# A gated feed-forward with layer norm on one core: the normalisation of a chunk placed one chunk further ahead

## The edit

All statistics of a chunk move one chunk further ahead, against the gated part. On ScalarE the root of chunk c + 2 and the square of chunk c + 3 follow the three gelus of chunk c. On VectorE the reciprocal of chunk c + 1 is cut into two halves of 256 columns, one ahead of the first multiply and one behind the second, the centring is that of chunk c + 3, and epsilon is added for chunk c + 2 after the third multiply. There are three centred buffers instead of two. On TensorE the mean is that of chunk c + 3, and the variance of chunk c + 2 stands after the third pair of matmuls up. The first two means no longer wait for the loads. The loops are unrolled, the ninth round of statistics is gone, GpSimd no longer settles its waits by hand, and in layer 0 the preparation of the next layer's tables stands after the second norm instead of the first.

```diff
-        centred = [sb(f"centred{n}", [P, BANK]) for n in range(2)]
+        centred = [sb(f"centred{n}", [P, BANK]) for n in range(3)]
...
-                def norm(n, u):
-
-                    pool.wait_ge(rstd_done, n + 1)
-                    settle(pool, held)
-
-                    if not isinstance(n, int):
-                        pool.wait_ge(up_done, (n - 1) * 3)
-                        settle(pool, held)
-                    pool.tensor_tensor(normed[u][:], centred[u][:], rstd[:], ALU.mult).then_inc(normed_done, 1)
-
-                norm(0, 0)
-                if tables:
-                    tables.prepare(pool, layer + 1)
-                with pool.Fori(0, CHUNKS // 2) as cc:
-                    for u in range(2):
-                        norm(cc * 2 + u + 1, 1 - u)
+                for n in range(CHUNKS):
+                    pool.wait_ge(rstd_done, 2 * n + 2)
+                    if n >= 2:
+                        pool.wait_ge(up_done, 3 * (n - 1))
+                    pool.tensor_tensor(normed[n % 2][:], centred[n % 3][:], rstd[:], ALU.mult).then_inc(normed_done, 1)
+                    if n == 1 and tables:
+                        tables.prepare(pool, layer + 1)
...
+                pe.wait_ge(ready, 1)
+                mean(0)
+                mean(1)
                 pe.wait_ge(loaded, 64)
-                pe.wait_ge(ready, 1)
-
                 for k in range(2):
                     for j in range(3):
                         mm = pe.matmul(g.ps[0:SIZES[j], 7, 3 * k + j:3 * k + j + 1], w1[:, unit_cols(k, j)], cols[:, 1:2],
                                        start=True, stop=True)
                 mm.then_inc(shift_mm, 1)
+                var(0)
+                mean(2)
+                var(1)
                 pe.wait_ge(folded, 1)
-                mean(0, 0)
-                var(0)
-                mean(1, 1)
-                with pe.Fori(0, CHUNKS // 2) as cc:
-                    for u in range(2):
-                        c = cc * 2 + u
-                        var(c + 1)
-                        up(c, u, 0)
-                        up(c, u, 1)
-                        mean(c + 2, (c + 2) % CHUNKS)
-                        down(c, u, 0)
-                        up(c, u, 2)
-                        down(c, u, 1)
-                        down(c, u, 2)
+                for c in range(CHUNKS):
+                    up(c, 0)
+                    up(c, 1)
+                    if c + 3 < CHUNKS:
+                        mean(c + 3)
+                    down(c, 0)
+                    up(c, 2)
+                    if c + 2 < CHUNKS:
+                        var(c + 2)
+                    down(c, 1)
+                    down(c, 2)
...
-                square(0, 0)
+                square(0)
                 root(0)
-                square(1, 1)
+                square(1)
+                root(1)
+                square(2)
                 if tables:
                     tables.round_up(act, layer + 1)
-                with act.Fori(0, CHUNKS // 2) as cc:
-                    for u in range(2):
-                        c = cc * 2 + u
-                        root(c + 1)
-                        gate(c, u, 0)
-                        gate(c, u, 1)
-                        gate(c, u, 2)
-                        square(c + 2, u)
+                for c in range(CHUNKS):
+                    gate(c, 0)
+                    gate(c, 1)
+                    gate(c, 2)
+                    if c + 2 < CHUNKS:
+                        root(c + 2)
+                    if c + 3 < CHUNKS:
+                        square(c + 3)
...
+                def invert(n, half):
+                    dve.wait_ge(std_done, n + 1)
+                    if n >= 1 and half == 0:
+                        dve.wait_ge(normed_done, n)
+                    part = slice(half * BANK // 2, (half + 1) * BANK // 2)
+                    dve.reciprocal(rstd[:, part], std[:, part]).then_inc(rstd_done, 1)
...
+                centre(0)
+                centre(1)
                 dve.wait_ge(loaded, 64)
-
                 dve.tensor_scalar(w1_scaled[:], w1[:], cols[:, 0:1], None, ALU.mult)
+                add_eps(0)
...
-                centre(0, 0, 0)
-                add_eps(0)
-                invert(0)
-                centre(1, 1, 1)
-                with dve.Fori(0, CHUNKS // 2) as cc:
-                    for u in range(2):
-                        c = cc * 2 + u
-                        add_eps(c + 1)
-                        multiply(c, u, 0)
-                        multiply(c, u, 1)
-                        centre(c + 2, (c + 2) % CHUNKS, u)
-                        invert(c + 1)
-                        multiply(c, u, 2)
-                        add(c, u)
+                invert(0, 0)
+                invert(0, 1)
+                add_eps(1)
+                centre(2)
+                for c in range(CHUNKS):
+                    if c + 1 < CHUNKS:
+                        invert(c + 1, 0)
+                    multiply(c, 0)
+                    multiply(c, 1)
+                    if c + 1 < CHUNKS:
+                        invert(c + 1, 1)
+                    if c + 3 < CHUNKS:
+                        centre(c + 3)
+                    multiply(c, 2)
+                    if c + 2 < CHUNKS:
+                        add_eps(c + 2)
+                    add(c)
```

More of the change, by code:

```diff
@@ L1922, in mlp @@
             "mean_done", "centred_done", "square_done", "var_done", "eps_done", "std_done", "rstd_done", "normed_done"))
-        up_done, gelu_done, hidden_done, down_done, z_done, held = map(sem, (
-            "up_done", "gelu_done", "hidden_done", "down_done", "z_done", "held"))
+        up_done, gelu_done, hidden_done, down_done, z_done = map(sem, ("up_done", "gelu_done", "hidden_done", "down_done", "z_done"))
         def unit_cols(k, j):
@@ L1928, in unit_cols, with z_chunk @@
             return slice(start, start + SIZES[j])
-        def z_shifted(z, c):
-            return z[:, ds(c // 2, 1), ds((c % 2) * BANK, BANK)].rearrange("p a t -> p (a t)")
+        def z_chunk(z, c):
+            return z[:, c // 2, c % 2 * BANK:(c % 2 + 1) * BANK]
         with nc.Block() as block:
@@ L1962, in _, with mean @@
             @block.tensor
             def _(pe):
-                def mean(n, c):
-                    pe.wait_ge(centred_done, n + 1)
-                    pe.matmul(g.ps[:, 0, :], mean_of[:], z_shifted(g.zB, c), start=True, stop=True).then_inc(mean_done, 1)
+                def mean(n):
+                    if n >= 1:
+                        pe.wait_ge(centred_done, n)
+                    pe.matmul(g.ps[:, 0, :], mean_of[:], z_chunk(g.zB, n), start=True, stop=True).then_inc(mean_done, 1)
                 def var(n):
@@ L1970, in var, with up @@
                     pe.wait_ge(square_done, n + 1)
-                    pe.wait_ge(eps_done, n + 1)
+                    if n >= 1:
+                        pe.wait_ge(eps_done, n)
                     pe.matmul(g.ps[:, 1, :], mean_of[:], squares[:], start=True, stop=True).then_inc(var_done, 1)
-                def up(c, u, j):
-                    i = 3 * u + j
+                def up(c, j):
+                    i = 3 * c + j
                     pe.wait_ge(normed_done, c + 1)
-                    pe.wait_ge(hidden_done, c * 3 + j + 1)
+                    if i >= 2:
+                        pe.wait_ge(hidden_done, i - 1)
@@ L1978, in up, with down @@
                     for k in range(2):
-                        mm = pe.matmul(g.ps[0:SIZES[j], 2 + 2 * k + i % 2, :], w1_scaled[:, unit_cols(k, j)], normed[u][:],
+                        mm = pe.matmul(g.ps[0:SIZES[j], 2 + 2 * k + i % 2, :], w1_scaled[:, unit_cols(k, j)], normed[c % 2][:],
                                        start=True, stop=True)
                     mm.then_inc(up_done, 1)
[L1983 to L1987, removed]
+                def down(c, j):
+                    pe.wait_ge(hidden_done, 3 * c + j + 1)
+                    if j == 0 and c >= 2:
+                        pe.wait_ge(z_done, c - 1)
+                    pe.matmul(g.ps[:, 6 + c % 2, :], w2[0:SIZES[j], j, :], hidden[j][0:SIZES[j], :], start=(j == 0),
@@ L1988, in down @@
                               stop=(j == 2)).then_inc(down_done, 1)
-                pe.sem_inc(down_done, 3)
+                pe.wait_ge(ready, 1)
+                mean(0)
+                mean(1)
                 pe.wait_ge(loaded, 64)
-                pe.wait_ge(ready, 1)
                 for k in range(2):
@@ L2015, in _, with square @@
             @block.scalar
             def _(act):
-                def square(n, u):
-                    act.wait_ge(centred_done, n + 2)
-                    if not isinstance(n, int):
+                def square(n):
+                    act.wait_ge(centred_done, n + 1)
+                    if n >= 1:
                         act.wait_ge(var_done, n)
-                    act.activation(squares[:], centred[u][:], ACT.Square).then_inc(square_done, 1)
```

(46 more changed lines are left out.)

## What the kernel has to compute

```python
h = shift_token(x)
mu = h.mean(-1, keepdims=True)
var = h.var(-1, keepdims=True)
h = (h - mu) / jnp.sqrt(var + 1e-05) * lg + lb
h = h @ w1 + b1            # 128 -> 2 x 341
a, g = jnp.split(h, 2, axis=-1)
h = a * jax.nn.gelu(g, approximate=False)
x = x + h @ w2 + b2        # 341 -> 128
```

## Baseline

| | |
|---|---|
| time before, median of three | 3749.52 us |
| profiled execution, its own time | 3738.38 us |
| its span | 3735.7 us |
| PE busy | 3281.9 us (88%) |
| DVE busy | 2754.0 us (74%) |
| ACT busy | 2104.1 us (56%) |
| POOL busy | 1261.7 us (34%) |
| granted TensorE clock, mean | 0.937 |

### One profiled run, no edit

The page is one execution under the profiler, slowest core; times in us unless marked ns, Lnnn a source line. Parts: engine busy times, 40 slices in busy tenths (PEclk is TensorE's granted clock), DMA queues, the critical chain, the costliest instruction groups (busy, mean ns, idle before and its releaser), DMA issues. The chain is left out here.

```text
span 3735.7 us, 90433 instructions
## 1 busy us (share of the span) xinstructions
PE 3281.9 (88%) x35156; PEld 2205.1 (59%) x35156; DVE 2754.0 (74%) x5822; ACT 2104.1 (56%) x4223; POOL 1261.7 (34%) x873
## 2 busy tenths in 40 slices
PE   5799999959996999999999999997599977798876
PEld 3455555538885566656666665665477753577742
DVE  4577777545556888888888888886688866687756
ACT  2255555533333666666666666665476654576643
POOL 0000000010001343334334333433588861687740
PEclk7699998969997999999999999999699989899988
DMA  3210000010001222222222222222000000000000
GB/s 104 94 26 18 25 20 20 8 41 1 0 0 43 50 54 50 53 56 52 50 56 55 51 52 57 53 50 56 10 2 1 0 29 0 1 1 2 1 7 23
DMA packets 315523, 119.01 MB, mean 32 GB/s; under 512 B 290595, under 2 KB 304555, under 8 KB 314476
## 3 DMA queue, kind: packets, MB, share of 16 engines
q1 hardware_dynamic: 315164, 113.97, 12.0%
HBM read 36.23 MB, written 10.53 MB: 13 GB/s over the span
## 5 line engine op out<-in xcount | busy, mean ns | idle before, releaser
L1019 DVE CUSTOM_DVE_ANT_0 ps<-ps,a_later 128x1024 f32<-128x1024 f32 x512 | 625.6, 1222 | 195.8 <-PE ps L931 195.2
L1049 ACT ACTIVATE a_probs<-ps,a_row_min 128x1024 f32<-128x1024 f32 x512 | 573.0, 1119 | 332.4 <-DVE a_row_min L1019 332.3
L1025 DVE STREAM_TRANSPOSE a_probs<-a_probs 128x1024 f32<-128x1024 f32 x512 | 635.5, 1241 | 1.7 <-ACT a_probs L1049 1.6
L931 PE MATMUL ps<-a_k_part,a_q_part 64*128 64x512 f32 x3072 | 489.6, 427 | 43.9 <-ACT a_probs L1049 43.2
L968 PE MATMUL ps<-a_probs,a_v_all 32*64 32x256 f32 x16384 | 508.7, 381 | 12.2 <-issue 10.6
L742 ACT ACTIVATE a_probs_T<-ps 128x512 f32<-128x512 f32 x576 | 312.3, 595 | 254.1 <-PE ps L596 218.3
L968 PEld LDWEIGHTS ps<-a_probs,a_v_all 32*64 32x64 f32 x16384 | 353.0, 131 | 149.5 <-issue 94.0
L896 POOL TENSOR_TENSOR a_q_part<-a_whole,a_q_part 128x512 fp32r<-128x512 f32 x128 | 161.3, 1282 | 820.3 <-ACT a_whole L1058 820.3
L931 PEld LDWEIGHTS ps<-a_k_part,a_q_part 64*128 64x128 f32 x3072 | 254.9, 186 | 269.0 <-issue 156.2
L684 DVE TENSOR_REDUCE a_maxima<-ps 128x1 f32<-128x512 f32 (+3 forms) x512 | 246.3, 502 | 125.8 <-PE ps L568 125.7
L1740 ACT ACTIVATE t_probs<-ps,t_minus_max,t_inv_norm 128x192 f32<-128x192 f32 x512 | 254.7, 507 | 67.2 <-DVE t_minus_max L1828 62.6
(11 more groups left out here) (228 smaller groups left out, 6582.6 us busy)
## 6 DMA issues: line engine op xcount, KB each, us to landing
a_v_all<-a_v_own SPq DMA_DIRECT2D x1024, 64.0 KB, 2.1
qk_dram<-pj_part SPq DMA_DIRECT2D x16, 512.0 KB, 3.5
a_q_rows<-qk_dram SPq DMA_DIRECT2D x192, 32.0 KB
a_k_rows<-qk_dram SPq DMA_DIRECT2D x192, 32.0 KB
mirrored<-bias_dram SPq DMA_DIRECT2D x2, 2048.0 KB
a_w_raw<-in_w_out SPq DMA_DIRECT2D x128, 32.0 KB, 2.2
e_w<-in_w SPq DMA_DIRECT2D x3, 1024.0 KB
x<-in_x_in SPq DMA_DIRECT2D x4, 512.0 KB, 5.6
```

The costliest lines, as they stand in the source:

```text
L931: mm = pe.matmul(score_bank(k, c), q_parts[J % 2][of_q][rows, w * P:(w + 1) * P], k_parts[J % 2][of_k][rows, :], start=(m == 0), stop=(m = ...
L1019: dve.tensor_tensor_reduce(out=two, in0=two, in1=later[:, at:at + SEQ], scale=1.0, scalar=3e38, op0=ALU.add, op1=ALU.min, accum_out=row_mi ...
L1025: dve.transpose(own, own).then_inc(turned, 1)
L1049: act.activation(probs[J % 2][:, w, :], two, ACT.Exp, bias=row_min[:, slot:slot + 1], scale=-1.0, accum_out=row_sum[:, J % 2, w:w + 1]).th ...
```

## Expected

The prediction took the order of waits to bound the loop. Savings per layer of 21 us (seven periods), 3 (last chunk) and 5 (start) make 29, in both layers 59: 3749.5 - 59 = 3690 us, range 3668 to 3712.

## On the chip

The kernel now needs 1.5% less time.

The changed kernel takes 3695.85 us (median of four runs, 3692.86 to 3700.97) against 3749.6 us before: a ratio of 0.9846, 95% interval 0.9807 to 0.9884. The profiled execution took 3692.86 us, with a span of 3691.1 us and a mean granted clock of 0.935.

The account below looks back on a forecast made before the run.

Parts of the forecast that it names:

- The wait order bounds the loop, not an engine: Loop over eight chunks in each of two layers: bound by the order of waits, 13.04 us a chunk.
- the third gelu behind the whole reciprocal: Within a chunk: the third gelu and its multiply were said to wait for the whole 3.35 us reciprocal.
- All of the 13.04 us laid to the order of the work: Chunk period before, multiply of chunk 0 to that of chunk 7: 91.29 / 7 = 13.04 us, put down to waits.
- TensorE is what is left: Changed loop: 22 TensorE passes a chunk, 9.46 us, 9.85 at clock 0.96, taken as 10.0 with one small wait.
- The seven periods, 21 us, and 3 more for the last chunk: Per layer: seven chunk periods save 7 x 3.04 = 21 us; the last chunk, without a ninth reciprocal, about 3.
- The start of the stage: Start of each layer's stage: first mean near the memset instead of 6.9 us later, counted as 5 us saved.
- The strongest way to the other side: TensorE without pauses granted half its clock: 18.9 us a chunk, 94 us more, 3844 us; chance of slower 0.02.

## Afterwards

### Why the prediction was right

The forecast was 3690 us, 59 us less; measured were 3695.85 us, 54 us less, and 61 us less within the two feed-forwards (one in each layer, from the memset at its start to its last residual add). A chunk's third multiply is its last gated one, and a period runs from one chunk's to the next's. The main cause is that the change takes the serial chain (variance, root, reciprocal, norm) off the path of each chunk, and the waits that its looped form added: over the first six periods of layer 1 a chunk fell from 13.17 us to 9.70 us. In layer 1, where 29.6 us went, the old order unrolled, without the ninth round of statistics and without GpSimd's extra waiting step, saved 11.3 us (125.66 to 114.36), the look-ahead with three buffers and the earlier means 13.2 us more (to 101.17), and cutting the reciprocal the last 5.1 us (to 96.10).

- **The wait order bounds the loop, not an engine: right.** With almost the same work on each engine, a chunk took 11.98 us in the old order unrolled, 11.30 with the reciprocal in halves, 10.58 in the new order with a whole reciprocal or with two centred buffers, and 9.70 as changed. One reading of the chain was off: I had the third gelu behind the whole reciprocal. Only its multiply stood there: in the kernel before, the gelu started at 3648.47 behind its matmuls and was done at 3649.15, and the multiply started at 3649.97, when the reciprocal was over.
- **All of the 13.04 us laid to the order of the work: wrong.** This is the step that failed. The old order took 11.98 us a chunk once it was unrolled. Of the 11.3 us that this saved in layer 1, 4.2 us come from the ninth round of statistics, which nothing uses (3.6 us in the last period, 12.26 to 8.70, and 0.6 in the one ahead of it). Most of the rest is every second chunk: three of the seven periods took 13.53 us or more, against 11.98. With ScalarE alone put back into a loop the second period was 13.35 us again, because the root's table load at the head of the loop stood behind the wait for the variance. That is 1.37 us, and 4.1 us if each of the three periods lost as much. Another 1.8 us went with a lower clock, told below. The last 1.2 us, some 0.2 us a period, no run took apart; GpSimd's extra waiting step is one candidate. The sign was in the profile before, ScalarE on the timeline of layer 1:

```profile
3640.83 1.28 ACT L2027 ACT_TABLE_LOAD   x1 [4.69 <-DVE m_variance L2075]
...
3650.13 1.28 ACT L2027 ACT_TABLE_LOAD   x1 [0.46 <-DVE m_rstd L2081]
3654.29 0.63 ACT L2027 ACTIVATE m_std<-m_variance 128x512 f32<-128x512 f32 x1 [2.88 <-DVE m_variance L2075]
3654.94 1.28 ACT L2033 ACT_TABLE_LOAD   x1
3656.23 1.26 ACT L2033 ACTIVATE m_gelu<-ps,m_b 128x512 f32<-128x512 f32 x2
```

  In one chunk the load came after 4.69 us of waiting for the variance, in the next it was over before the variance was there. I had averaged over both. The forecast of the time didn't suffer, since the change removes both causes and the forecast was added up from what is left; that it came out says nothing for this step.
- **TensorE is what is left, 9.46 us at full clock, 9.85 at 0.96, and 10.0 with one small wait: 9.70 measured.** The clock was 1.00 in the loops, so nothing of the 4% came. But TensorE alone doesn't set the 9.70; this part of the reasoning was incomplete. In chunks 5 and 6 the mean is gone, 0.86 us less for TensorE, and their periods stay at 9.70. The timeline of the changed kernel there:

```profile
3645.18 1.51 DVE L2080 SCALAR_TENSOR_TENSOR zA<-ps,m_cols,zB 64x512 f32<-64x512 f32 x2 [0.62 <-PE ps L1978]
...
3646.73 1.75 DVE L2064 RECIPROCAL m_rstd<-m_std 128x256 f32<-128x256 f32 x1
3647.06 0.69 ACT L2026 ACTIVATE m_gelu<-ps,m_b 128x512 f32<-128x512 f32 x1
3648.51 1.57 DVE L2072 SCALAR_TENSOR_TENSOR m_hidden<-ps,m_b,m_gelu 128x512 f32<-128x512 f32 x2
...
3649.32 1.13 PE L1978 MATMUL ps<-m_hidden,m_w 128*128 128x512 f32 x2 [0.74 <-DVE m_hidden L2072]
...
3652.20 0.68 ACT L2026 ACTIVATE m_gelu<-ps,m_b 85x512 f32<-85x512 f32 x1 [2.90 <-PE ps L1970]
...
3652.92 0.75 DVE L2072 SCALAR_TENSOR_TENSOR m_hidden<-ps,m_b,m_gelu 85x512 f32<-85x512 f32 x1 [1.17 <-ACT m_gelu L2026]
```

  The first gelu was ready at 3647.75 and the multiply began at 3648.51, when the half reciprocal was over. By this timeline a ring sets the pace: last matmul down, residual add (1.5 us), half reciprocal (1.75), first multiply (0.75), first matmul down and third matmuls up, third gelu (0.68), third multiply (0.75), and the last matmul down again. It closes in 9.70 us, hardly longer than TensorE's own 9.46 (56.73 us in six chunks), so both are nearly full at once. No run changed the ring by itself; what speaks for it is that TensorE waited 0.74 us here and the period stayed.
- **The seven periods, 21 us, and 3 more for the last chunk, a layer: 24.3 measured, but not in these parts.** The seven periods alone, 91.29 to 67.02 us, gave all of it: six went from 79.03 to 58.21, 20.8 less, and the last, in which the ninth reciprocal had stood, from 12.26 to 8.81, 3.5 less. What follows the last third multiply hardly changed (3.56 and 3.47 us). Seven periods at the forecast 10.0 us are 70.0, 3.0 more than measured: 1.8 of it is the pace of 9.70, 1.2 the shorter last period. So the 3 us of the last chunk measured 1.2, and a pace taken 0.3 us too slow made up the rest; that the sum comes out so closely is partly luck.
- **The start of the stage: 5 us forecast, 5.2 measured in layer 1 and 7.3 in layer 0,** from the memset to the third multiply of chunk 0 (30.81 to 25.61 us, and 32.58 to 25.25). In layer 1, of the 6.7 us by which the first mean came earlier, 4.4 reached the first matmul up. In layer 0 the first mean of the kernel before had stood 8.51 us behind the memset and not 6.95, and 6.0 us reached the first matmul up.
- **The strongest way to the other side, a TensorE at half clock, did not come.** Without pauses it was granted 1.00 in both loops. The loss was in the kernel before: two of the seven periods of layer 1 took 14.45 us instead of 13.53, and windows inside the first of them show a granted clock of 0.69 in four microseconds, against 1.00 in the ten before:

```profile
3660.00:3670.00 10.00, 7.74 (x18) 2.95 (x16) 4.98 (x5) 4.63 (x6) 1.26 (x1) 1.00 0.00 0
3670.00:3674.00 4.00, 2.70 (x4) 1.02 (x5) 3.51 (x4) 1.03 (x2) 0.00 (x0) 0.69 0.00 0
```

  The matmuls of TensorE there, behind the same matmuls one pair of chunks earlier:

```profile
3645.59 1.13 PE L1987 MATMUL ps<-m_hidden,m_w 128*128 128x512 f32 x2 [2.17 <-DVE m_hidden L2088]
3646.56 1.88 PE L1979 MATMUL ps<-m_normed,m_w_scaled 128*85 128x512 f32 x4
...
3671.30 1.88 PE L1987 MATMUL ps<-m_hidden,m_w 128*128 128x512 f32 x2 [2.18 <-DVE m_hidden L2088]
3672.97 2.87 PE L1979 MATMUL ps<-m_normed,m_w_scaled 128*85 128x512 f32 x4
```

  Part of those four microseconds ran at the lower of the two levels, 1.2 GHz, and it cost 0.92 us twice a layer. The matmuls slowed at the end of a pause of 2.18 us; a pause of 2.17 us one pair of chunks earlier went without it, so what brings it is left open. With the old order unrolled the clock was 1.00; with ScalarE alone put back into a loop one period fell to 0.88 again and took 13.98 us instead of 13.35. It is one more thing that the changed kernel didn't pay and that I had not counted. Only the start of the stage runs at a low clock in both kernels (0.67 from the memset to the first third multiply of layer 1).
- **The 5 us between the forecast saving of 59 us and the 54 us of the medians** can't be laid to the change. The ratio's interval spans 43 to 72 us, the feed-forwards alone saved 61, and the stages ahead of them differed by 12.7 us between the two profiled executions, at clocks of 0.89 and 0.86 in their first 600 us.

### What to carry to other kernels

When a statistic, a root and a reciprocal stand between two chunks of matmuls, take them one chunk further ahead, give the look-ahead its third buffer (without it 5.9 us of 29.6 were lost here), and cut the longest instruction so that a half fits into each wait. Read a looped kernel chunk by chunk, not by the average: here two alternating periods, 12.17 and 13.53 us, came mostly from a table load that stood elsewhere at the head of the loop than in its second half. Where a change is worth 1% of the kernel, compare the stage itself; the whole here moved by 10 us and more with the clock of stages that nobody touched.

### What the runs showed of the hardware

- **A table load of ScalarE hides in a wait or doesn't, by the place the compiler gave it.** It took 1.28 us everywhere. At the head of a loop the root's load came after the wait for the variance (4.50 and 4.69 us idle, then the load, then the root); in the second half of the loop and in the unrolled kernels it came before it. The Trainium skill, page "ScalarE activation tables: per-element evaluation and per-set limits", section "Table sets in the compiler and the runtime", says that the back end places the table loads per block; the traces fit this, since the head of the looped block is where the load moved.
- **A switch of table cost its load and little more.** In the kernel before the root ended at 3654.92, the load ran from 3654.94 to 3656.22, and the gelu began at 3656.23. The Trainium skill, page "ScalarE: Activation LUTs", section "What ACT_TABLE_LOAD costs", has 1283 ns for the load and adds a drain of some 1380 ns, 2.66 us in all. The first figure is that of the trace, the second doesn't show in it; the measurement decides.
- **A reciprocal divides at little loss:** 128x512 took 3.35 us, each half of 128x256 1.69 to 1.75 us, two in a row 3.37 us.
- **GpSimd began its norm 0.25 us sooner once the loop was unrolled and the extra step after each wait was gone.** The norm began 0.33 us after the reciprocal's end before (3650.06 to 3650.39) and 0.08 us after in the changed kernel (3622.64 to 3622.72).
